# Two graph layers on one core: the first layer's output norm taken into its tile loop, rows projected before the adjacency product, and two sets of PSUM banks there

**Profiler page.** How to read it: one execution, slowest core, us unless ns; L and a number is a source line. 1 busy time by engine, 2 the same in 40 slices (tenths; PEclk the granted TensorE clock), 3 DMA queues, 4 the chain that set the end, 5 groups by cost and what they waited for, 6 DMA issues and landing times.

```text
span 3149.4 us, 40936 instructions
## 1 busy us (share of the span) xinstructions
PE 2831.4 (90%) x11860; PEld 2083.3 (66%) x11860; DVE 2232.1 (71%) x5194; ACT 1732.4 (55%) x3052; POOL 39.9 (1%) x67
## 2 busy tenths in 40 slices
PE   5699999999998599999999999999942799999998
PEld 4377777777776266666666666666631588888886
DVE  4477677677676588888888888888846566666663
ACT  3677777777773776676776766767511321112110
POOL 0000000000000000000000000000000000000000
PEclk9899999999999799999999999999976999999999
DMA  1111111111111001110001001101020011122110
GB/s 45 46 45 56 56 45 46 66 45 45 64 46 64 25 34 35 36 42 34 33 34 45 34 34 36 42 34 33 33 102 0 22 70 70 72 84 77 70 72 27
DMA packets 31984, 149.39 MB, mean 47 GB/s; under 512 B 4353, under 2 KB 11072, under 8 KB 31424
## 3 DMA queue, kind: packets, MB, share of 16 engines
q1 hardware_dynamic: 31808, 147.76, 13.2%
HBM read 142.63 MB, written 3.41 MB: 46 GB/s over the span
## 4 chain that ended last, share of the span: by engine, by line
PE 69%; DVE 11%; issue 6%; DVEq 5%; ACT 4%; ACTq 4%; DMA 0%; SPq 0%
PE bank_s L451 20%; PE bank_xa L405 12%; PE bank_xa L577 9%; PE bank_l L583 9%; PE bank_l L439 6%; PE bank_m L405 4%; PE bank_t L394 3%; PE bank_l L394 2%; DVE tops L1180 2%; DVE a_buf L936 2%; DVE cand L945 2%; ACTq L689 1%; ACTq L664 1%; PE bank_m L416 1%; ACTq L654 1%
## 5 line engine op out<-in xcount | busy, mean ns | idle before, releaser
L451 PE MATMUL bank_s<-fb,ring 128*128 128x512 f32 x1352 | 616.8, 592 | 0.0
L451 PEld LDWEIGHTS bank_s<-fb,ring 128*128 128x128 f32 x1352 | 254.2, 189 | 236.7 <-issue 227.1
L439 PE MATMUL bank_l<-kq,q_st 128*128 128x512 f32 (+1 forms) x728 | 320.4, 582 | 74.6 <-ACT e L601 70.3
L405 PE MATMUL bank_xa<-xs,tr 128*128 128x256 f32 x1352 | 326.6, 383 | 48.5 <-ACT tr L601 48.5
L601 ACT ACTIVATE e<-bank_l 128x512 f32<-128x512 f32 (+1 forms) x364 | 197.4, 567 | 264.1 <-PE bank_l L439 256.9
L451 PE MATMUL bank_s<-xs,ring 128*128 128x257 f32 x1352 | 326.8, 380 | 0.0
L405 PE MATMUL bank_xa<-xa,tr 128*128 128x256 f32 x1352 | 321.0, 379 | 0.0
L405 PEld LDWEIGHTS bank_xa<-xs,tr 128*128 128x128 f32 x1352 | 246.7, 189 | 100.2 <-ACT tr L601 67.6
L405 PEld LDWEIGHTS bank_xa<-xa,tr 128*128 128x128 f32 x1352 | 251.9, 189 | 86.3 <-issue 56.7
L583 PE MATMUL bank_l<-xa,kq 128*128 128x257 f32 x1352 | 299.5, 381 | 2.2 <-DVE kq L1285 2.2
L577 PE MATMUL bank_xa<-xs,e 128*128 128x256 f32 x1352 | 298.2, 380 | 1.1 <-ACT fb L601 1.1
(11 more groups left out here) (185 smaller groups left out, 3640.7 us busy)
## 6 DMA issues: line engine op xcount, KB each, us to landing
ring<-in_adj_t SPq DMA_DIRECT2D x104, 832.0 KB, 4.4
e<-in_adj_t SPq DMA_DIRECT2D x52, 832.0 KB, 5.7
fb<-in_x SPq DMA_DIRECT2D x2, 3328.0 KB, 11.6
out<-stage SPq DMA_DIRECT2D x25, 128.0 KB, 1.7
q_st<-kq SPq DMA_DIRECT2D x52, 32.0 KB, 1.8
kq<-in_u_all SPq DMA_DIRECT2D x1, 1536.0 KB, 6.4
ring<-in_rows SPq DMA_DIRECT2D x1, 640.0 KB, 4.1
ring<-in_wh SPq DMA_DIRECT2D x1, 260.0 KB, 2.8
```

The lines of the kernel that those rows point to most:

```text
L405: last = mm(o, tr[par][:, b * P:(b + 1) * P], other, start=start, stop=stop)
L439: mm(bank_l[c % 3][:, 0:width], q_st[par][:, :], kq[step][:, c * LC:c * LC + width], start=True, stop=True).then_inc(l_done, 1)
L451: last = mm(bank_s[:, 0:width], ring[:, half, b * P:(b + 1) * P], src[:, j * row:j * row + width], start=(j == 0), stop=(j == NT - 1))
```

**Timings so far.**

| what | value |
|---|---|
| median of 3 runs | 3152.02 us (3138.55 to 3153.31) |
| the profiled execution, its time / its span | 3151.14 / 3149.4 us |
| TensorE busy, share of the span | 2831.4 us, 90% |
| VectorE / ScalarE / GpSimd busy | 2232.1 (71%) / 1732.4 (55%) / 39.9 us (1%) |
| 1100 to 2290 us (second step): TensorE / VectorE / ScalarE busy | 1188.58 / 994.70 / 828.59 of 1190 us, granted clock 1.00 |
| 2350 to 2420 us: TensorE / VectorE busy | 1.25 / 55.60 of 70 us |
| 2520 to 3149 us: TensorE / VectorE / ScalarE busy | 600.86 / 381.88 / 106.29 of 629 us |
| VectorE bn_stats 128x256 / bn_aggr / a copy of 128x4 | 0.42 / 0.17 / 0.17 us each |
| ScalarE activation 128x256 with scale and bias / of one column | 0.60 / 0.20 us each |
| GpSimd copy 128x512 | 0.80 us each |

**Computes.**

```python
h = relu(layernorm(x));  x = x + L0(h, adj)        # x: 3327 x 256, adj: 3327 x 3327, about 1% filled
h = relu(layernorm(x));  x = x + L1(h, adj, adj)

def L0(X, S, W1, W2, W3, U1, U2, U3, gamma, beta):
    S = S + eye(n)
    Rf = S / clip(S.sum(axis=1, keepdims=True), 1e-12); Rb = S / clip(S.sum(axis=0), 1e-12)[:, None]
    Xf = Xb = Xa = X;  Z = 0
    for s in range(2):
        A = softmax of (Xa @ W1) @ W2 @ (Xa @ W3).T, cut in each row to the top values that hold 0.9 of its mass
        Xf = Rf @ Xf;  Xb = Rb @ Xb;  Xa = A @ Xa
        Z = Z + (Xf @ U1[s] + Xb @ U2[s] + Xa @ U3[s])
    return layernorm(X + Z) * gamma + beta

def L1(x, adj_a, adj_b, W_sa, a_sa, W_gcnb, b_gcnb, Wa, ba, Wb, bb):
    attn_a = sigmoid(concatenate([adj_a @ x, x], 1) @ Wa.T + ba)   # adj_a and adj_b are the same matrix here
    attn_b = sigmoid(concatenate([adj_b @ x, x], 1) @ Wb.T + bb)
    h = x @ W_sa
    scores = (h @ a_sa[0, :256])[:, None] + (h @ a_sa[0, 256:])[None, :]
    e = where(adj_a != 0, exp(-leaky_relu(scores, 0.01)), 0)
    x_a = (e / (e.sum(axis=1, keepdims=True) + 1e-5)) @ h
    x_b = adj_b @ (x @ W_gcnb) + b_gcnb
    return sigmoid(attn_a * x_a + attn_b * x_b)
```

**Change tried.**

- In the second step, behind `add_y`, VectorE takes the statistics of that tile of Y, ScalarE makes the root by Ln and Exp and scales the row, GpSimd multiplies by gamma, adds beta and adds the tile of x, which is loaded by a DMA of 128 KB for each tile; one iteration later VectorE takes the statistics of the new row (`x1_stats`). The pass over all tiles behind the step is gone. The new x stays in `xs`.
- The loads of the last stage's weights no longer wait for the last Y, but stand behind the last x row's load.
- `h_product` also multiplies the transposed rows by wg (W_gcnb and the two gate columns), four matmul instructions of 258 columns more for a tile, into `g_rows`, with one more copy on ScalarE. It has two sets of three PSUM banks, used in turn. VectorE's copy of the normed rows to `xs` is gone there.
- `layer` multiplies the adjacency blocks with `g_rows` (258 columns) instead of the rows (256 columns). The transposition of its result, the copies on ScalarE that go with it and the product with wg are gone.

```diff
@@ sync
+            def load_x_row(t):
+                sp.wait_ge(x1_ready, 1 + t)
+                sp.dma_start(x_st, x[:, bass.ds(t * D, D)]).then_inc(x_row_in, 16)
+                def loads(k, par):
+                    if real(k + 2):
+                        sp.wait_ge(l_done, NL * (step * NT + k + 1))
+                        load_q(step, k + 2, par)
+                    if real(k):
+                        load_adj(step, k)
+                    if step == 1 and real(k - 3):
+                        load_x_row(k - 3)
             sp.wait_ge(adj_used, 4 * NT + 2)
-            sp.wait_ge(y_ready, 1 + NT)
             sp.dma_start(wh_sb, wh).then_inc(late_in, 16)
...
-            sp.dma_start(x1, x).then_inc(x_in, 16)
@@ gpsimd
+            def layer_out(t):
+                pool.wait_ge(y_normed, t + 1)
+                pool.wait_ge(x_row_in, 16 * (t + 1))
+                row = xs[:, bass.ds(t * W, D)]
+                nc.gpsimd.tensor_tensor(row, row, gamma, ALU.mult)
+                pool.drain()
+                nc.gpsimd.tensor_tensor(row, row, beta[:, :], ALU.add)
+                pool.drain()
+                nc.gpsimd.tensor_tensor(row, row, x_st, ALU.add).then_inc(x1_ready, 1)
+            with pool.Fori(2, NT) as k:
+                stage_rows(k)
+                layer_out(k - 2)
@@ tensor
+                    to_hh, to_g, to_sl = h_banks[1 - par]
...
+                    for c in range(2):
+                        mm(to_g[:, 0:W], t[:, c * P:(c + 1) * P], wg_sb[:, c * W:(c + 1) * W],
+                           start=(c == 0), stop=(c == 1))
             def layer(k, par):
-                g = chunk_base(2) + NT + k
                 pe.wait_ge(full_in[par], 32 * (k // 2 + 1))
-                pe.wait_ge(ts_ready, 1 + k)
+                pe.wait_ge(comb_ready, k + 1)
                 for j in range(NT):
-                    last = mm(bank_xa[:, 0:D], e_buf[par][:, j * P:(j + 1) * P], xs[:, j * W:j * W + D],
+                    last = mm(bank_t[par][:, 0:W], e_buf[par][:, j * P:(j + 1) * P], g_rows[:, j * W:(j + 1) * W],
...
-                pe.wait_ge(ts_ready, 1 + k + 1)
-                transpose_chunk(g, par, two_blocks(ts_st))
-                pe.wait_ge(comb_ready, k + 2)
-                use_chunk(g, par, [(bank_l[2][:, 0:W], c, wg_sb[:, c * W:(c + 1) * W], c == 0, c == 1)
-                                   for c in range(2)])
@@ scalar
+            def y_norm(t):
+                root, offset, row = rstd[:, bass.ds(t, 1)], shift[:, bass.ds(t, 1)], x1_row(t)
+                act.wait_ge(y_stats, t + 1)
+                nc.scalar.activation(root, mvs[:, bass.ds(2 * t + 1, 1)], ACT.Ln, bias=eps)
+                act.drain()
+                nc.scalar.activation(root, root, ACT.Exp, scale=-0.5)
+                act.drain()
+                copy(offset, mvs[:, bass.ds(2 * t, 1)], root)
+                act.drain()
+                nc.scalar.activation(row, row, ACT.Identity, scale=root, bias=offset).then_inc(y_normed, 1)
@@ iteration(k), at its end
+                    if step == 1 and real(k - 2):
+                        y_norm(k - 2)
@@ h_product
+                    copy(g_rows[:, bass.ds((k - 1) * W, W)], of_g[:, 0:W])
@@ layer
-                    copy_chunk(chunk_base(2) + NT + k - 1, 1 - par, 2 * P)
...
-                    act.wait_ge(ts_done, k + 1)
-                    copy(ts_st, bank_xa[:, 0:D]).then_inc(ts_ready, 1)
@@ vector, add_y(k)
+                V.bn_stats(bst[0][:, :], y)
+                dve.drain()
+                V.bn_aggr(mv[:, 0:2], bst[0][:, :])
+                dve.drain()
+                V.tensor_tensor(mvs[:, bass.ds(2 * k, 2)], mv[:, 0:2], signs, ALU.mult).then_inc(y_stats, 1)
+            def x1_stats(k):
+                dve.wait_ge(x1_ready, k + 2)
+                V.memset(mv[:, 2:4], 0.0)
+                V.bn_stats(bst[1][:, :], xs[:, bass.ds(k * W, D)])
+                dve.drain()
+                V.bn_aggr(mv[:, 2:4], bst[1][:, :])
+                dve.drain()
+                V.tensor_copy(mvs[:, bass.ds(2 * k, 2)], mv[:, 2:4])
@@ iteration(k), behind row_max(k + 1), add_self(k - 1) and add_y(k - 2)
+                    if step == 1 and real(k - 3):
+                        x1_stats(k - 3)
@@ behind the loop
-            with dve.Fori(0, PAIRS) as pr:
-                pair_stats(lambda k: xs[:, bass.ds(k * W, D)], pr)
-            norms(2)
-            dve.wait_ge(x_in, 32)
             dve.wait_ge(late_in, 64)
...
-            with dve.Fori(0, PAIRS) as pr:
-                both = [(2 * pr + u, (work, work2)[u]) for u in range(2)]
...
-                pair_stats(lambda k: x1[:, bass.ds(k * D, D)], pr)
-            norms(3)
-            copy_rows(chunk_base(2), NT)
+            x1_stats(NT - 1)
+            norms(2)
+            copy_rows(chunk_base(2), NT, False)
```

More of the change, by code:

```diff
@@ L94, in build @@
         ident = sb("ident", [P, P])
-        ones = sb("ones", [P, P])
+        ones = sb("ones", [P, 1])
         wqk = sb("wqk", [P, 2 * P])
-        w_left = wqk
         w1t_sb = e_buf[1][0:DA, 0:D]
@@ L143, in build @@
         cand_tie = sb("cand_tie", [P, 8 * SEGMENTS[1]])
-        cand_val = sb("cand_val", [P, 8 * SEGMENTS[1]])
-        cand_rank = cand_left
+        cand_rank, cand_val = cand_left, cand
+        w_left = (cand_left, cand_tie)
         ranked = sb("ranked", [P, DEPTH[1]])
@@ L171, in build @@
         gb_sb = sb("gb_sb", [P, 2])
-        x1 = fb[:, 0:NT * D]
-        slb = fb[:, NT * D:NT * D + NP]
+        x0 = fb[:, 0:NT * D]
+        g_rows = fb[:, 0:NT * W]
+        slb = fb[:, NT * W:NT * W + NP]
         hh = xa
         u_sb = kq[0][:, 0:6 * 2 * D]
+        x_st = kq[0][:, 6 * 2 * D:7 * 2 * D - D]
+        gamma = wqk[:, 0:D]
+        beta = sb("beta", [P, D])
+        norm_consts = sb("norm_consts", [P, 3])
+        signs, eps = norm_consts[:, 0:2], norm_consts[:, 2:3]
         flat_ring = ring[:, :, :].rearrange("p a b -> p (a b)")
@@ L179, in build @@
         wg_sb = flat_ring[:, 2 * WH:2 * WH + 2 * W]
-        rows_sb = flat_ring[:, 2 * WH + 2 * W:2 * WH + 2 * W + 5 * D]
-        gamma, beta, a_left, a_right, b_gcn = (rows_sb[:, i * D:(i + 1) * D] for i in range(5))
-        ts_st = stage[:, 0:D]
+        rows_sb = flat_ring[:, 2 * WH + 2 * W:2 * WH + 2 * W + 3 * D]
+        a_left, a_right, b_gcn = (rows_sb[:, i * D:(i + 1) * D] for i in range(3))
         work = stage[:, 2 * D:3 * D]
@@ L191, in build @@
         bank_m = ps("bank_m", [P, LC])
+        h_banks = ((bank_s, bank_xa, bank_m), bank_l)
         chunk_bank = [*bank_t, *bank_l, *bank_t, *bank_l[:2], bank_t[1]]
@@ L224, in build @@
         y_ready = sem("y_ready")
+        ln_in = sem("ln_in")
+        x_row_in = sem("x_row_in")
+        y_stats = sem("y_stats")
+        y_normed = sem("y_normed")
+        x1_ready = sem("x1_ready")
         staged = sem("staged")
@@ L232, in build @@
         et_ready = sem("et_ready")
-        ts_done = sem("ts_done")
-        ts_ready = sem("ts_ready")
+        gcn_done = sem("gcn_done")
         att_done = sem("att_done")
@@ L275, in _ @@
                 sp.sem_inc(out_sent[u], 16)
-            for from_one in (kq_ready, xa_ready, a_ready, y_ready, hh_ready, sl_ready, ts_ready):
+            for from_one in (kq_ready, xa_ready, a_ready, y_ready, x1_ready, hh_ready, hh_ready, sl_ready):
                 sp.sem_inc(from_one, 1)
-            sp.dma_start(x1, x).then_inc(x_in, 16)
+            sp.dma_start(x0, x).then_inc(x_in, 16)
+            sp.dma_start(beta[:, :], rows[:, D:2 * D]).then_inc(ln_in, 16)
             sp.dma_start(w1t_sb, w1t).then_inc(w_in, 16)
@@ L305, in _ @@
                     sp.dma_start(u_sb, u_all).then_inc(u_in, 16)
-                with sp.Fori(0, PAIRS - 1) as pr:
-                    for u in range(2):
[L308 to L312, removed]
+                    sp.dma_start(gamma, rows[:, 0:D]).then_inc(ln_in, 16)
+                def loads(k, par):
[6 more added lines that the diff above has]
+                        load_x_row(k - 3)
+                for k in range(4):
+                    loads(k, k % 2)
+                with sp.Fori(2, PAIRS - 1) as pr:
+                    for u in range(2):
+                        loads(2 * pr + u, u)
+                for k in range(NT - 2, NT if step == 0 else NT + 3):
+                    loads(k, k % 2)
             sp.wait_ge(adj_used, 4 * NT + 2)
-            sp.wait_ge(y_ready, 1 + NT)
             sp.dma_start(wh_sb, wh).then_inc(late_in, 16)
             sp.dma_start(wg_sb, wg).then_inc(late_in, 16)
-            sp.dma_start(rows_sb, rows).then_inc(late_in, 16)
+            sp.dma_start(rows_sb, rows[:, 2 * D:5 * D]).then_inc(late_in, 16)
             sp.dma_start(gb_sb[:, :], gate_bias).then_inc(late_in, 16)
-            sp.dma_start(x1, x).then_inc(x_in, 16)
             def load_full(k, par):
@@ L337, in _ @@
                     sp.wait_ge(et_ready, 2 * pr + u + 1)
-                    sp.wait_ge(ts_done, 2 * pr + u + 1)
```

(103 more changed lines are left out.)

**Estimate beforehand.** TensorE was taken to bound the kernel in the second step and the last layer, standing still 95.3 us between them. Terms: 82 - 7 + 45 + 14 - 4 = 130 us less, so 3022 us, range 2999 to 3056 us.

**Effect.** The edit saved 4.6% of the run time.

The changed kernel takes 3004.39 us (median of 4 runs, 2994.04 to 3010.53) against 3149.75 us for the kernel before (4 runs, 3138.55 to 3153.31): a ratio of 0.954, with a 95% interval of 0.9516 to 0.9565. It is 4.6% faster. The profiled execution took 2999.51 us, with a span of 2997.4 us (before: 3151.14 and 3149.4 us).

What follows compares the result with a forecast made beforehand.

Steps and rivals of the forecast that it cites:

- The pause: Between the second step and h_product: TensorE's 95.3 us standstill shrinks to a chain of 13 us, saving 82 us.
- The rows' projection: In h_product: four more matmul instructions a tile add 22 us, the second bank set gives back 15.0 us; net 7 us more.
- The last layer's tiles and its end: In layer: transposition, its copy and the wg product go, 1.73 us in 25 tiles, 43 us, and 2 us at the end.
- The start of the last layer: First attention product to next adjacency product: ScalarE's copy of the transposed chunk behind tile 2's exponentials goes, saving 14 us.
- The second step: In its tile loop: VectorE gets about 2.5 us more a tile, just fitting its 3.2 us wait; 4 us allowed.
- The way to the other side: `x1_stats` waits until VectorE paces the second step; 6 us more in each of 26 tiles gives 3178 us; chance of slower 0.03.

**Why the prediction was right, and where its terms were off.**

The kernel became 145 us faster in the medians (3149.75 to 3004.39 us); 130 us less and 3022 us were forecast. The main cause is that TensorE no longer stands still while VectorE goes over all tiles to norm the first layer's output: its wait between the second step and the rows' projection fell from 95.3 to 11.1 us, 84.2 us. With the norm put into the tile loop alone, and the last layer left as it was, the longest wait there was 11.0 us. The second cause is the projection moved ahead of the adjacency product: alone, with the pause kept, it made the kernel 59 us faster (3140.28 to 3080.87 us). The norm alone, which also had the second bank set of the rows' projection, gave 101 us by its trace; the two do not add up, since that bank set stands in both.

- **The pause, forecast 82 us.** 84.2 us. The step held; what was left was estimated at 13 us and took 11.1 us. It ends with two things at once: GpSimd finished the last row at 2317.28 us, and the last of the weights' loads, which stand in the queue behind the last x row's load, landed at 2317.16 us. VectorE had waited 3.0 us for that load, and then made the weights' sums and the last row's statistics.
- **The rows' projection, forecast 7 us more.** 2.7 us more: this term was sized too high. It charged 22 us for the products with W_gcnb and the gate columns and gave back only the 15.0 us that the profile put down to waits for ScalarE. With two bank sets the products also close up: the four instructions of the product with W_sa take 0.88 us in the chain where they took 1.14 us behind a wait. A tile went from 2.39 to 2.41 us with 0.87 us of products more. About half of the 2.7 us lies in the first tile instead: from the start of its products to those of the second it took 5.10 us where it took 3.72 us, in stretches with granted clocks of 0.53 and 0.67. What the second set is worth was measured: with one set a tile takes 3.54 us and the kernel 30.5 us longer; and with two sets but without the added products a tile takes 1.74 us.
- **The last layer's tiles and its end, forecast 45 us.** 43.2 and 1.9 us. The saving per tile, forecast 1.73 us, held: 1.72 us. But it was counted 25 times, and the first of the 25 places is part of the layer's start, which has a term of its own; 24 places give 41 us. The sum came out all the same, by luck: the second adjacency product became 1.8 us shorter (13.17 to 11.33 us), since it no longer follows a long gap (the granted clock of its first 8 us had been 0.72), and the forecast had no term for that.
- **The start of the last layer, forecast 14 us.** 14.0 us. The cause that was named, ScalarE's copy queued behind the exponentials of a later tile's scores, is shown: with nothing but these two jobs swapped in the kernel before, that stretch fell from 27.27 to 15.08 us. An edit of three lines had a quarter of the second cause's gain.
- **The second step, forecast 4 us more.** Nothing: a tile takes 48.46 us before and after. This term was sized too high: VectorE got 1.3 us more of work a tile (762.01 to 786.47 us in 19 tiles), not 2.5 us, its wait for the logits took that up (57.5 to 22.4 us), and it never waited for the new row. The way to the other side that was feared, that the new row's statistics (`x1_stats`) hold up the step, did not come about.
- **What was not in the forecast.** The terms, so corrected, make 140.6 us. The profiled executions differ by 152 us, of which 11.4 us arise in the first 80 us, which the change does not touch (the last section); that the medians differ by 145 us has most likely the same reason. Of the 18 us between 3022 and 3004 us, 11 come from the terms above; the other 7 go with this draw, since the forecast started from a median of 3152 us, which lies in the upper of the two groups of runs.

GpSimd's new work did not slow VectorE down: VectorE's two products of 128x3328 with two inputs took 3684 and 3685 ns on average in the second step, before and after. The three new operations of 0.69 us a tile do not run beside that product but beside a search for the row's largest values, which has one input. It was GpSimd that waited, in a copy which both kernels have (the last section). The Trainium skill, in "GPSIMD Engine Reference", section 8 (Key points), says that GpSimd shares its SBUF interfaces with VectorE, with contention where an instruction of VectorE has two SBUF inputs. The trace agrees: in the stretch of 19 tiles each of GpSimd's 19 copies began during such a product and ended about 0.47 us behind it.

**What to carry to other kernels.**

A pass over all tiles that one engine makes between two loops can cost the bounding engine its whole length, here 95 us. Taken tile by tile into the loop before, it cost nothing, since VectorE waited 3.2 us a tile there and got 1.3 us of work more; compare each engine's wait in the loop with what it gets. A small matmul behind a large one can be moved ahead of it by associativity, and then its transposition, its copy and the waits between them go as well. Price it together with a second set of banks: here the added products cost 0.67 us a tile (1.74 to 2.41 us), and the second set, which had taken a tile from 2.39 to 1.74 us, paid for them. And look at a loop's first tiles by themselves: a short copy queued behind a long job of a later tile cost 12 us once there and nothing in the tiles after.

**What the runs showed of the hardware.**

**The first projection runs at one of two speeds, in the same kernel.** The projection of the first 80 us has the same work in every kernel here. In the profiled execution of the kernel before, the chain shows four matmul instructions of 128 columns at 1.22 us up to the stage's end, at 78 us. In the one after, it shows them at 1.22 us in three tiles and at 0.67 us from 42.6 us on, and the stage ends at 68 us. The chain of waits of the kernel after, 36 to 50 us:

```profile
39.16 1.21 PE bank_m L462 x4
40.82 1.22 PE bank_m L462 x4
42.60 0.71 PE bank_m L462 x4
...
45.06 0.67 PE bank_m L462 x4
```

TensorE had done the same work before that point in both. Of the other profiled executions, those of the kernel with only the projection moved and of the one with only the norm in the tile loop behaved like the kernel after (3 slow tiles). The kernel before with ScalarE's copy put ahead of the exponentials behaved like the kernel before (24 slow pieces in the chain), and the kernel with one bank set lay between them (19). The row of the two traces for 30 to 60 us gives a granted clock of 1.00 for both (PE busy, instructions, granted clock, DMA share, GB/s):

```profile
30.00:60.00 30.00, 22.69 (x84) 1.00 0.00 0
```

```profile
30.00:60.00 30.00, 21.34 (x110) 1.00 0.00 0
```

84 instructions against 110 in the same 30 us, and 1.22 us against 0.67 us, fit the levels of 1.2 and 2.4 GHz, though the printed clock does not show it. A comparison supports this: two transpositions took 0.63 us in the slow tiles here and 0.64 us in the first tile of `h_product` (at 2328.71 us in the kernel after, in a stretch with a granted clock of 0.50), and 0.38 us in later tiles at 1.00. That it is the clock remains inferred.

The Trainium skill, in "TensorE: Matmul & The Clock Gate", section "What's actually happening", says that the engine begins throttled, that activity releases it, and that the number of slow matmuls varies from run to run. The traces agree that it varies, with 3 slow tiles in one and all tiles in another; but that second stretch is some 150 instructions long, where the page counts 6, 11 or 14 for one kernel. Its section "Seeing it yourself" warns that the recorded clock events can be unreliable, which these rows fit.

The runs form two groups accordingly: of the 13 runs of the kernel before, eight lie between 3138.32 and 3142.04 us and five between 3147.24 and 3152.98 us; the four of the changed kernel are 2994.04 and 2999.51, and 3009.26 and 3010.53 us. That the groups are the two speeds of this stage is inferred from the profiled executions, which are one to a kernel: those with the slow stage, at 3151.14 us and, with ScalarE's copy moved, at 3137.47 us, lie in the upper group of their kernel, and those with three slow tiles not. Taken like with like, 2999.51 us lies 141 us below 3140.28 us, the median of the kernel before, and the two runs near 3010 us as far below its upper group, which fits the 140.6 us that the terms sum to.

**The same draw at the layer's start.** The first attention product of the last layer follows a wait of 2.1 or 2.2 us in all of these kernels. It took 13.24 us in the changed kernel, where the granted clock of the stretch was 0.79, and 11.56 us with one bank set, at a clock of 1.00, behind the same wait.

**GpSimd's copy and VectorE's two-input product exclude each other.** GpSimd's copy of 128x512 took 797 ns on average before and 1486 ns in the second step of the kernel after, with nothing changed in its instruction. In that stretch of the kernel before (1246 to 2160 us), 18 of 19 copies met no such product and took 0.62 us; the nineteenth took 4.05 us. In the kernel after each of the 19 begins inside a product and takes 1.1 to 2.0 us. Timelines of the kernel before and then of the kernel after (start, us, instruction):

```profile
2154.22 3.68 DVE L890 SCALAR_TENSOR_TENSOR junk<-e,guess 128x3327 uint8<-128x3327 f32 x1
2154.31 4.05 POOL L370 COPY stage<-fb 128x512 f32 x1 [47.50 <-PE bank_t L394]
```

```profile
1316.91 3.68 DVE L1086 SCALAR_TENSOR_TENSOR a_buf<-a_buf,tau,e 128x3328 f32<-128x3328 f32 x1
1319.15 1.91 POOL L396 COPY stage<-fb 128x512 f32 x1 [34.87 <-PE bank_t L440]
```

The copy ends 0.46 us behind the product in the first (2158.36 against 2157.90) and 0.47 us in the second (1321.06 against 1320.59), wherever in the product it began, and the product keeps its 3.68 us. In a later tile of the kernel before, the two began within 0.02 us of each other; there the copy ran at its own speed and the product took 4.12 us:

```profile
2202.75 4.12 DVE L890 SCALAR_TENSOR_TENSOR junk<-e,guess 128x3327 uint8<-128x3327 f32 x1
2202.77 0.62 POOL L370 COPY stage<-fb 128x512 f32 x1 [44.06 <-PE bank_t L394]
```

Beside an instruction of VectorE with one input GpSimd was not held up:

```profile
1328.68 3.63 DVE L1245 MAX8 tops<-e 128x8 f32<-128x3327 f32 x1
1331.18 0.64 POOL L407 TENSOR_TENSOR xs<-xs,beta 128x256 f32 x1
```

The copy moved into the product's time with the change; it is off the path and cost the kernel nothing.
